# A transformer layer as one program without stages: feed-forward pieces placed between the attention steps of later tiles

### Which function is being tuned?

```python
def ternary_quant(w):
    scale = mean(|w|) + 1e-8
    return clip(round(w / scale), -1, 1) * scale

def attn(x, W_qkv, W_out, b_out):          # 16 heads of 32, rotary positions
    q, k, v = split(x @ W_qkv);  q, k = rotate(q), rotate(k)
    scores = q @ k.T / sqrt(32)            # only keys j with i - 128 <= j <= i
    return softmax(scores) @ v @ W_out + b_out

def ffn(x, W_up, W_gate, W_down):          # 512 -> 2048 -> 512, ternary weights
    hidden = silu(x @ Wq_up.T) * (x @ Wq_gate.T)
    return hidden @ Wq_down.T

x = x + layernorm(attn(layernorm(x), W_qkv, W_out, b_out))
x = x + layernorm(ffn(layernorm(x), W_up, W_gate, W_down))
```

### What was edited?

There is one list of 332 slots instead of three stages. Attention step s runs in slot s (0 to 255). From slot 64 on, two tiles behind, each slot also has one feed-forward piece: the up product of a pair of hidden chunks in even slots, the gate product in odd ones, and half of the down product of two pairs earlier. The feed-forward block works on halves of 256 tokens: 16 halves of 8 pairs. The slots after 255 hold only feed-forward pieces.

PSUM is divided anew: three banks for the projections, of which the third goes to the up and gate products from slot 64 until attention ends, one bank for the weighted values (two before), two for the down product.

The three weights are loaded twice, in pieces, during the first two tiles: once for the sums (ScalarE, slots 1 to 30), once for the comparisons (VectorE, slots 16 to 63). In those two tiles the probabilities are transposed by TensorE, in fp32 through the two banks of the down product, instead of by DMA. x is loaded twice as well, once for the layer norm and once for the residual, and isn't held whole. The sigmoid becomes a tanh with the rest of the formula in two VectorE operations, and the low part of the hidden values moves from VectorE to GpSimd.

```diff
+LEAD = 2
+BY_PE = LEAD * UNITS
+PROBS, PARTS, TURNED = 4, 2, 4
...
+HT = 2
+PAIRS = FC // 2
+ALL_PAIRS = HALVES * PAIRS
+HELD = 4
+DOWN_LAG = 2
+FF_FIRST = LEAD * UNITS
+TAIL = ALL_UNITS + LAG + 2
...
+BANK, PRIOR = [], []
+for _n in range(len(JOBS)):
+    BANK.append(_n % 3 if _n <= THREE else [b for b in (0, 1) if b != (BANK[-1] if BANK[-1] < 2 else BANK[-2])][0])
+    PRIOR.append(max((m for m in range(_n) if BANK[m] == BANK[_n]), default=None))
...
+def ff_jobs_at(s):
+    jobs = []
+    for half in range(HALVES):
+        for t in range(HT):
+            if s == ff_first_slot(half) - HT + t:
+                jobs.append(("FT", half * HT + t))
+    q, odd = divmod(s - FF_FIRST, 2)
+    if 0 <= q < ALL_PAIRS:
+        jobs.append(("G" if odd else "U", q))
+    return jobs
+FF_JOBS, FF_BANK, FF_PRIOR = [], [], []
+for _s in range(END):
+    for _job in ff_jobs_at(_s):
+        _n = len(FF_JOBS)
+        FF_JOBS.append(_job)
+        if _s < TAIL:
+            FF_BANK.append(2)
+        else:
+            FF_BANK.append([3, 4, 2][_n % 3])
+        FF_PRIOR.append(max((m for m in range(_n) if FF_BANK[m] == FF_BANK[_n]), default=None))
...
+def high_units(s):
+    if s < BY_PE:
+        return [s - 1] if s else []
+    return ([s - 1] if s == BY_PE > 0 else []) + ([s] if s < ALL_UNITS else [])
...
-        attention(nc, X, ident, minus_half, weights, w_up_in, w_up, partial,
-                  x, w_qkv, w_out, b_out, cos_t, sin_t, bands, ident_in)
-        ffn(nc, X, ident, minus_half, weights, partial, w_gate, w_down, out)
...
-        O_ps = [ps("O0"), ps("O1")]
-        J_ps = [ps(f"J{b}") for b in range(BANKS)]
+        J_ps = [ps(f"J{b}") for b in range(3)]
+        S_ps = [ps("S0"), ps("S1")]
+        O_ps = ps("O")
+        Y_ps = [ps("Y0"), ps("Y1")]
+        FF_ps = [J_ps[0], J_ps[1], J_ps[2], S_ps[0], S_ps[1]]
+        PT_ps = Y_ps
...
+        def sum_chunks_at(s):
+            return [c for c in range(3 * CHUNKS) if s == 1 + c * 5 // 8]
+        def cut_chunks_at(s):
+            return [c for c in range(3 * CHUNKS) if s == 16 + c]
...
         @block.sync
+            def load_x1(tile, t):
+                k = tile % 2 * TT + t
+                at_least(sp, stored[k], 16 * (tile // 2))
+                sp.dma_start(X1[:, k, :], x_rows[:, tile * TT + t, :]).then_inc(x1_loaded[k], 16)
...
-            sp.dma_start(X[:, 2 * TT:, :], x_tiles[:, 2 * TT:, :]).then_inc(x_rest_in, 16)
...
+            for s in range(END):
+                i, u = divmod(s, UNITS)
+                if BY_PE <= s < ALL_UNITS:
+                    turn(s)
+                for move, g, ahead in moves.get(u, ()):
+                    if i + ahead < NM and s >= 2:
+                        move(i + ahead, g)
+                if u == 19 and i + 1 < NM:
+                    load_tables(i + 1)
+                for m in range(2, 3 * PIECES):
+                    if s == max(1 + 2 * m * 5 // 8 - 2, 0):
+                        load_for_sum(m)
+                for m in range(3 * PIECES):
+                    if s == 16 + 2 * m - 3:
+                        load_for_cut(m)
+                if 22 <= u < 22 + TT and i + 2 < NM:
+                    load_x(i + 2, u - 22)
...
         @block.gpsimd
+            def hidden_low(q):
+                pool.wait_ge(h_hi_done, q + 1)
+                pool.tensor_tensor(h[:, q % HELD, 1, :], hid[:, q % 2, :], h[:, q % HELD, 0, :],
+                                   ALU.subtract).then_inc(h_lo_done, 1)
...
         @block.scalar
+            def p_high(U):
+                if U < BY_PE:
+                    act.wait_ge(pt_done, U + 1)
+                    at_least(act, av_done, U + 1 - TURNED)
+                    nc.scalar.activation(turned[:, U % TURNED, 0:4, :].rearrange("p c q -> p (c q)"), PT_ps[U % 2][:],
+                                         ACT.Copy, scale=P_SCALE).then_inc(p_hi_done, 1)
+                else:
+                    act.wait_ge(exp_done, U + 1)
+                    k = U - PARTS
+                    if k >= BY_PE:
+                        act.wait_ge(p_turned[k % TURNED], 16 * ((k - BY_PE) // TURNED + 1))
+                    nc.scalar.activation(parts[:, U % PARTS, 0, :], prob[:, U % PROBS].rearrange("p h k -> p (h k)"),
+                                         ACT.Copy, scale=P_SCALE).then_inc(p_hi_done, 1)
...
+            def gate_curve(q):
+                act.wait_ge(up_done, q + 1)
+                at_least(act, hid_done, q - 1)
+                nc.scalar.activation(sig[:, q % 2, :], FF_ps[FF_BANK[FF_NUMBER[("U", q)]]][:], ACT.Tanh,
+                                     scale=sig_scale[:]).then_inc(sig_done, 1)
...
+            def absolute_sum(c):
+                m = c // 2
+                act.wait_ge(sum_loaded[m % 2], 16 * (m // 2 + 1))
+                chunk = raw_sum[:, m % 2, c % 2 * CHUNK:(c % 2 + 1) * CHUNK]
+                nc.scalar.activation(chunk, chunk, ACT.Abs,
+                                     accum_out=partial[:, c // CHUNKS, c % CHUNKS:c % CHUNKS + 1]).then_inc(abs_done, 1)
...
         @block.vector
+            def cut(c):
+                n, m = c // CHUNKS, c // 2
+                at = slice(c % CHUNKS * CHUNK, (c % CHUNKS + 1) * CHUNK)
+                chunk = raw_cut[:, m % 2, c % 2 * CHUNK:(c % 2 + 1) * CHUNK]
+                if c % 2 == 0:
+                    dve.wait_ge(cut_loaded[m % 2], 16 * (m // 2 + 1))
+                dve.wait_ge(thresholds, 2 * n + 2)
+                nc.vector.tensor_scalar(flat[n][:, at], chunk, minus_half_mean[:, n:n + 1], None,
+                                        ALU.is_lt, saturate=False).then_inc(below_done, 1)
+                dve.wait_ge(below_done, c + 1)
+                nc.vector.scalar_tensor_tensor(flat[n][:, at], chunk, half_mean[:, n:n + 1], flat[n][:, at],
+                                               ALU.is_gt, ALU.subtract, saturate=False).then_inc(cut_done, 1)
...
+            def gated(q):
+                dve.wait_ge(sig_done, q + 1)
+                nc.vector.scalar_tensor_tensor(sig[:, q % 2, :], sig[:, q % 2, :], 1.0,
+                                               FF_ps[FF_BANK[FF_NUMBER[("U", q)]]][:],
+                                               ALU.add, ALU.mult).then_inc(su_done, 1)
+            def hidden(q):
+                dve.wait_ge(su_done, q + 1)
+                dve.wait_ge(gate_done, q + 1)
+                at_least(dve, h_lo_done, q - 1)
+                nc.vector.scalar_tensor_tensor(hid[:, q % 2, :], FF_ps[FF_BANK[FF_NUMBER[("G", q)]]][:],
+                                               0.5 * H_SCALE / XN_SCALE ** 2, sig[:, q % 2, :],
+                                               ALU.mult, ALU.mult).then_inc(hid_done, 1)
...
         @block.tensor
+            def transpose_probs(U):
+                pe.wait_ge(exp_done, U + 1)
+                at_least(pe, p_lo_done, U - 1)
+                for a in range(4):
+                    e = pe.transpose(PT_ps[U % 2][:, a * P:(a + 1) * P],
+                                     prob[:, U % PROBS, a // 2, (a % 2) * P:(a % 2 + 1) * P], ident[:])
+                e.then_inc(pt_done, 1)
...
+            def ff_work(job):
+                kind, q = job
+                n = FF_NUMBER[job]
+                dst = FF_ps[FF_BANK[n]]
+                if FF_PRIOR[n] is not None:
+                    ff_emptied(pe, FF_JOBS[FF_PRIOR[n]])
+                elif FF_BANK[n] == 2:
+                    emptied(pe, JOBS[max(m for m in range(len(JOBS)) if BANK[m] == 2)])
+                else:
...
+                w = up_q if kind == "U" else gate_q
+                for a in range(2):
+                    c = 2 * pair + a
+                    for k in range(DC):
+                        for part, xT in enumerate((xT_hi, xT_lo)):
+                            e = pe.matmul(dst[:, a * HT * P:(a + 1) * HT * P], w[:, k, c * P:(c + 1) * P],
+                                          xT[:, half % 2, k, :],
+                                          start=(k == 0 and part == 0), stop=(k == DC - 1 and part == 1))
+                e.then_inc(up_done if kind == "U" else gate_done, 1)
+            def down(q, t):
+                half, pair = divmod(q, PAIRS)
+                pe.wait_ge(h_lo_done, q + 1)
+                if q == 0:
+                    pe.wait_ge(cut_done, 3 * CHUNKS)
+                    pe.wait_ge(p_lo_done, BY_PE)
+                if pair == 0:
+                    at_least(pe, z_copied, (half - 1) * HT + t + 1)
+                for a in range(2):
+                    for part in range(2):
+                        e = pe.matmul(Y_ps[t][:], h[:, q % HELD, part, (a * HT + t) * P:(a * HT + t + 1) * P],
+                                      down_q[:, 2 * pair + a, :],
+                                      start=(pair == 0 and a == 0 and part == 0),
+                                      stop=(pair == PAIRS - 1 and a == 1 and part == 1))
...
+            for s in range(END):
+                if 1 <= s <= BY_PE:
```

(249 more changed lines are left out.)

1088 lines of the change are left out of this document (358 added, 730 removed).

### What did one profiled run look like?

The page is one execution under the profiler, slowest core; times in us unless marked ns, Lnnn a source line. Parts: engine busy times, 40 slices in busy tenths (PEclk is TensorE's granted clock), DMA queues, the critical chain, the costliest instruction groups (busy, mean ns, idle before and its releaser), DMA issues. The chain is left out here.

```text
span 1570.3 us, 23805 instructions
## 1 busy us (share of the span) xinstructions
PE 1337.6 (85%) x7942; PEld 732.5 (47%) x7942; DVE 1078.8 (69%) x2567; ACT 725.6 (46%) x1410; POOL 497.0 (32%) x594
## 2 busy tenths in 40 slices
PE   3678979988897897888540799999999999999995
PEld 2355646555564655555320344444444444444442
DVE  3678979888897888889729545646465555556553
ACT  1465766667666666756535223232322323232321
POOL 2535664655656456565320000102010101101011
PEclk9888989999998999999675899999999999999998
DMA  9588889889898879889834000000000000000000
GB/s 349 143 176 173 169 194 178 160 184 187 167 171 189 178 155 189 171 169 179 160 139 184 0 1 0 28 1 28 0 28 1 0 28 0 28 1 28 1 28 27
DMA packets 363769, 164.62 MB, mean 105 GB/s; under 512 B 293632, under 2 KB 348160, under 8 KB 362624
## 3 DMA queue, kind: packets, MB, share of 16 engines
q1 hardware_dynamic: 363648, 163.11, 46.1%
HBM read 64.42 MB, written 25.17 MB: 57 GB/s over the span
## 5 line engine op out<-in xcount | busy, mean ns | idle before, releaser
L587 ACT ACTIVATE prob<-prob,peak 128x256 f32<-128x256 f32 x512 | 230.6, 498 | 180.1 <-DVE peak L709 178.9
L883 PE MATMUL J<-xnT,weights 128*128 128x512 f32 x512 | 257.9, 630 | 7.9 <-ACT xnT L571 7.9
L709 DVE CUSTOM_DVE_ANT_0 prob<-S,band,neg_score_scale 128x256 f32<-128x256 f32 x512 | 226.4, 479 | 35.1 <-DMA band<-in_bands 23.8
L1127 DVE SCALAR_TENSOR_TENSOR su<-U,sig 128x512 f32<-128x512 f32 x128 | 88.5, 692 | 198.6 <-ACT sig L1063 196.8
L718 DVE SCALAR_TENSOR_TENSOR parts<-prob,parts 128x512 f16<-128x512 f32 x256 | 209.8, 820 | 19.3 <-ACT parts L595 19.1
L1063 ACT ACTIVATE sig<-U,sig_scale 128x512 f32<-128x512 f32 x128 | 88.1, 688 | 231.3 <-PE U L1205 231.3
L1205 PE MATMUL U<-xT_hi,up_q 128*128 128x512 f16 x512 | 194.6, 380 | 0.0
L1205 PE MATMUL U<-xT_lo,up_q 128*128 128x512 f16 x512 | 194.6, 380 | 0.0
L1216 PE MATMUL Y<-down_q,h_hi 128*128 128x512 fp8e4 x512 | 194.1, 379 | 0.5 <-DVE h_lo L1138 0.5
L1205 PE MATMUL G<-xT_hi,gate_q 128*128 128x512 f16 x512 | 194.0, 379 | 0.0
L1205 PE MATMUL G<-xT_lo,gate_q 128*128 128x512 f16 x512 | 194.0, 379 | 0.0
(11 more groups left out here) (122 smaller groups left out, 1980.6 us busy)
## 6 DMA issues: line engine op xcount, KB each, us to landing
spill<-split SPq DMA_DIRECT2D x64, 256.0 KB, 2.6
Qp<-spill SPq DMA_DIRECT2D x128, 128.0 KB, 2.8
Kp<-spill SPq DMA_DIRECT2D x128, 128.0 KB, 2.9
out_x<-o_sb SPq DMA_DIRECT2D x8, 1024.0 KB, 4.3
X<-in_x SPq DMA_DIRECT2D x1, 6144.0 KB, 25.7
weights<-parts SPq DMA_TRANSPOSE x256, 3.2
Kc<-Kp SPq DMA_DIRECT2D x32, 128.0 KB, 3.0
w_gate_here<-in_w_gate SPq DMA_DIRECT2D x2, 2048.0 KB, 9.7
```

Source lines behind the costliest of these rows:

```text
L587: e = nc.scalar.activation(prob[:, u % 4, h, :], prob[:, u % 4, h, :], ACT.Exp, bias=peak[:, u % 4, h:h + 1], scale=-1.0)
L709: e = nc.vector.tensor_tensor_reduce(out=prob[:, u % 4, h, :], in0=S_ps[u % 2][:, h * 2 * P:(h + 1) * 2 * P], in1=(band0 if first_tile els ...
L883: e = pe.matmul(dst[:], W[:, s, c, g * P:(g + 1) * P], xnT[:, c, :], start=(c == 0), stop=(c == DC - 1))
L1127: nc.vector.scalar_tensor_tensor(su[:, c % 2, :], U_ps[c % 2][:], H_SCALE / XN_SCALE ** 2, sig[:, c % 2, :], ALU.mult, ALU.mult).then_inc( ...
```

### What were the times without the change?

| | before |
|---|---|
| median of 3 runs | 1574.18 us (1573.29 to 1575.99) |
| the profiled execution: its time, its span | 1572.07 us, 1570.3 us |
| mean granted TensorE clock | 0.940 |
| busy: TensorE matmul, weight load | 1337.6 us (85%), 732.5 us (47%) |
| busy: VectorE, ScalarE, GpSimd | 1078.8 us (69%), 725.6 us (46%), 497.0 us (32%) |
| moved by DMA | 164.62 MB |

### Faster or slower?

The kernel now needs 4.6% less time.

The changed kernel takes 1502.63 us (median of 4 runs, 1500.58 to 1503.36) beside 1575.09 us for the kernel before on the same chip: 0.9538 of it, 95% interval 0.9522 to 0.9555, so about 72 us faster. Its profiled execution has a span of 1498.8 us.

What follows compares the result with a forecast made beforehand. TensorE was taken to nearly bound attention and the feed-forward stage; from 1574 us, 66 of standstill and 55 of filled gaps go and 40 of comparisons come, giving 1493, about 1495 us, between 1445 and 1560.

Steps and rivals of the forecast that it cites:

- TensorE bounds both parts, so the overlap can only fill the gaps of attention: Six shared tiles: feed-forward work fills TensorE's idle time and clock loss in attention, at most 95 us, 55 us counted.
- The standstill between the stages: Between 800 and 900 us: TensorE is busy 34 us, so about 66 us of standing still fall away.
- The comparisons cost VectorE's free time in the first two tiles: First two tiles: 62 us of VectorE comparisons meet some 22 us free, so about 40 us are added.
- TensorE's transposes fit beside this: First two tiles: TensorE's transposes of the probabilities fit beside VectorE's comparisons, with no time added for them.
- Loads of x and the later end are taken as even: Loads of x and the kernel's end: taken to change nothing, 0 us in the sum.
- The strongest way to the other side: 192 shared slots: waits for the up and gate bank cost 0.55 us each, 106 us, giving 1600 us; chance of slower 0.13.

### Why the forecast came out right, and which of its terms did not

The main cause of the 72 us is the overlap of the feed-forward pieces with six of the eight attention tiles: by the traces the work of the two parts shrank by 56 us. With the overlap alone undone, the changed kernel took 1632.3 us instead of 1502.6: 130 us more, and more than the 1575 us of the kernel before. Taking the ternary weights out of a stage of their own gave almost nothing in sum: 74 us of standing still went, and 71 us came back in the first two tiles. The other 12 us came at the two ends.

**TensorE bounds both parts, so the overlap can only fill the gaps of attention: right.** The forecast counted 55 us from this, out of at most 95. By the two traces attention steps 64 to 255 with the last output projection and the feed-forward work shrank from 1240.1 to 1184.4 us, by 56. TensorE stands at 94.8% busy and full clock in the shared slots, against 84% and 0.94 in the same steps of attention before. The forecast read 87% and 0.95 from a hundred microseconds in the middle, so there was somewhat more to fill than it thought. That TensorE sets the time of the shared slots, and not the queues around it, is shown by a run with the two transposes that open each half moved forward in their slot: 11.7 us of TensorE's waits went and the time fell by 11.9 us. The Trainium skill, Perfetto Trace Analysis, "Optimization Strategy", says that where the most-contended engine of a kernel changes over time, interleaving the stretches may improve its performance. Here TensorE alone was full in the feed-forward stage, and in attention VectorE (86% of steps 64 to 255) was about as busy as TensorE (84%); this case agrees, by the 56 us.

The 56 us and the 130 us answer different questions. The change also gave up one of two banks of the weighted values and two of four buffers of the split probabilities. Attention alone in that layout takes 102.4 us per tile, where it took 91.3; inside the shared slots nothing of this is left among the waits of TensorE's matmuls. Against the attention of before the overlap is worth 56 us; against attention in the layout that the overlap needs, 130.

**The standstill between the stages: 66 us forecast, 74 in the traces.** The forecast looked at the hundred microseconds from 800 to 900 us alone. Ahead of them lay 3.3 us more, between the last weighted values and the last output projection, and 5.3 us of what it counted as work were the small matmuls of the weights' sums and the transposes that open the feed-forward stage.

**The comparisons cost VectorE's free time in the first two tiles: right, and that the size is close is partly luck.** The forecast took 62 us of comparisons less 22 us of free time, 40 us; with the comparisons alone taken out the kernel took 1467.6 us, 35 us less than with them. But in their new place the comparisons keep VectorE busy 80 us instead of 62, and VectorE had 32 us free in these steps before (busy 153.5 of 185.3), not 22. The same subtraction with these numbers would have given 48.

**"TensorE's transposes fit beside this": right, but it hid the term that was left out.** The forecast had no price for the sums of the absolute values. They are 39 us of ScalarE's in-order list within the first thirty slots, and wait 24 us for their loads, as two lines of the changed kernel show (its first 305 us):

```profile
L790 ACT ACTIVATE room<-room 128x512 f32<-128x512 f32 x48 | 29.8, 623 | 24.1 <-DMA room<-in_w_down 14.1 <-DMA room<-in_w_up 6.3 <-DMA room<-in_w_gate 3.7
L790 ACT ACTIVATION_READ_ACCUMULATOR room<-room 128x1 f32 x48 | 9.2, 191 | 0.0
```

With loads and sums taken out as well the kernel took 1426.7 us, another 41 us less, and the first two tiles took 183 us, as long as before the change (185). So the step of the forecast that failed is the sum for the first two tiles: +40 us, measured +71, because only VectorE was looked at. How the 41 us divide between ScalarE's time, the waits for data and the DMA queue wasn't separated, nor were the sums taken out with the comparisons left in. TensorE's transposes are no part of it: with the probabilities of these tiles sent through the DMA transpose instead, the kernel took 21 us longer with the weights' making in place and 28 us longer without it.

**"Loads of x and the later end are taken as even": 12 us to the good.** The first scores come 5.3 us earlier, and the end after the last down product is 7.0 us shorter; there a half of a tile is finished instead of a whole one.

**The strongest way to the other side, one shared bank for up and gate: such waits exist, but 0.19 us per slot instead of 0.55, and not the ones that were feared.** The forecast feared that each piece waits until a tanh and a product have emptied the bank; that costs 1.6 us in all the shared slots, because both are done while TensorE works at attention. Another 36 us of TensorE's waits for that bank come where a half of the tokens begins and its transposes use the bank too.

The sum of the forecast was -81 us, the measured one -72: the first two tiles were 31 us dearer than thought, the gap 8 and the two ends 12 us better, and the overlap 1 us better than counted. So the mechanism of the overlap and its size were right, but that the total is only 8 us off is partly luck: the 31 us that it missed were mostly made up by what the gap and the ends gave beyond the forecast.

### What carries over to other kernels?

When two parts that lean on the same engine are laid over each other, count only that engine's gaps and lost clock; here that gave 55 us forecast and 56 measured. When a stage is moved into another, price it on every engine whose list it enters, the in-order waits for its loads among them: 40 us were foreseen for VectorE's comparisons and 35 came, and 41 more came with ScalarE's sums and their loads. And judge a buffer by the schedule it is in: in the layout with the single bank and the two buffers, attention takes 11 us more per tile when it runs alone, and nothing of it can be seen in TensorE's waits when feed-forward pieces stand between its steps.

### What did the runs show of the hardware?

The comparisons in pieces of 512 columns take either a short or a long time. VectorE's, then GpSimd's instructions of the changed kernel in one stretch (start, us, instruction):

```profile
124.85 0.47 DVE L908 TENSOR_SCALAR up_q<-room,minus_half_mean 128x512 fp8e4<-128x512 f32 x1
125.36 0.77 DVE L911 SCALAR_TENSOR_TENSOR up_q<-room,half_mean,up_q 128x512 fp8e4<-128x512 f32 x1
...
129.30 1.15 DVE L908 TENSOR_SCALAR up_q<-room,minus_half_mean 128x512 fp8e4<-128x512 f32 x1
130.48 1.64 DVE L911 SCALAR_TENSOR_TENSOR up_q<-room,half_mean,up_q 128x512 fp8e4<-128x512 f32 x1
```

```profile
128.89 1.27 POOL L588 TENSOR_TENSOR swp<-swp,sinT 128x512 f32<-128x512 f32 x1 [3.31 <-DVE swp L864]
130.31 1.26 POOL L594 TENSOR_TENSOR rot<-rot,swp 128x512 f32<-128x512 f32 x1
```

The same two instructions take 0.47 and 0.77 us, and 1.15 and 1.64 us where a GpSimd operation on two SBUF tensors had started just before them. The end hangs on GpSimd's: of 48 of each, 15 of the first took 1.13 to 1.41 us and ended 0.28 to 0.29 us after a GpSimd operation, and 12 of the second took 1.64 us and ended 0.55 us after one, each as if most of its work was done only then. By these numbers (an estimate: 15 times 0.71 and 12 times 0.88 us) 21 of the 80 us of comparisons are such waits. The Trainium skill, SBUF — State Buffer, "Who interferes with whom", says that a VectorE instruction with two SBUF inputs, or in a two-port mode, and a GpSimd instruction that reads SBUF lock each other out for a whole instruction; these lines agree. No run here took GpSimd's operations away.

A DMA transpose isn't cheap just because it leaves TensorE alone. In the first two tiles, four fp32 transposes on TensorE for each step made the kernel 21 us (with the weights' making in place) and 28 us (without it) faster than the DMA transposes did, although the trace without the comparisons has 43 us of them in TensorE's busy time there.
